# Identity products on TensorE inside the waits of a two-layer decoder

**Profiler page.** One profiled execution on the slowest core, in us unless ns is written; L12 is line 12 of the kernel. 1 busy time (PEld: TensorE's weight loads), 2 busy tenths in 40 slices (PEclk: granted clock), 3 DMA queues, 4 the chain that ended last, 5 costly groups with the idle time before them and its releaser, 6 DMA issues. The chain is left out here.

```text
span 3401.9 us, 46531 instructions
## 1 busy us (share of the span) xinstructions
PE 2700.0 (79%) x15976; PEld 1883.2 (55%) x15976; DVE 1824.6 (54%) x3935; ACT 1382.5 (41%) x3071; POOL 967.5 (28%) x952
## 2 busy tenths in 40 slices
PE   4879889963879889964878889855878899748994
PEld 2547466742547456732447556633456566538994
DVE  4653357743654457743654357644554467644555
ACT  4615255512624245413524355414423355315662
POOL 1016311212016312211026212211035222117773
PEclk8969889966979889966969889967978899968997
DMA  2004000000003000000003000000003000007774
GB/s 72 6 14 136 1 1 1 1 18 15 4 26 127 0 1 1 1 19 14 20 13 124 1 1 1 1 19 14 20 29 108 0 1 1 1 24 236 221 220 132
DMA packets 86782, 139.88 MB, mean 41 GB/s; under 512 B 30038, under 2 KB 49184, under 8 KB 85516
## 3 DMA queue, kind: packets, MB, share of 16 engines
q1 hardware_dynamic: 81116, 124.88, 11.8%
q0 software_dynamic: 5440, 12.10, 1.1%
HBM read 124.49 MB, written 12.60 MB: 40 GB/s over the span
## 5 line engine op out<-in xcount | busy, mean ns | idle before, releaser
L1779 POOL TENSOR_TENSOR work<-work,KF 128x512 f32<-128x512 f32 x160 | 202.5, 1265 | 711.8 <-PE ps L1836 710.6
L1859 PEld LDWEIGHTS ps<-W2B,work 128*128 128x128 f32 x2560 | 303.9, 195 | 124.9 <-ACT work L1983 91.5
L1103 PE MATMUL ps<-parts 128*128 128x512 f32 x1440 | 352.9, 407 | 23.2 <-DVE work L1277 15.6
L1859 PE MATMUL ps<-W2B,work 128*128 128x64 f32 x2560 | 325.8, 281 | 14.0 <-DVE work L2031 14.0
L1103 PEld LDWEIGHTS ps<-parts 128*128 128x128 f32 x1440 | 281.7, 197 | 97.1 <-issue 37.3
L1110 POOL TENSOR_TENSOR parts<-work,parts 128x256 fp32r<-128x256 f32 (+1 forms) x252 | 283.8, 1141 | 64.3 <-ACT parts L1553 43.2
L1983 ACT ACTIVATE work<-work 128x512 f32<-128x512 f32 x320 | 195.3, 630 | 217.4 <-DVE work L2053 217.3
L2053 DVE TENSOR_TENSOR work<-ps,TB 128x512 f32<-128x512 f32 x320 | 205.2, 682 | 94.5 <-PE ps L1849 93.8
L1849 PE MATMUL ps<-work,W1S 64*128 64x512 f32 x640 | 180.6, 640 | 17.1 <-DVE work L2053 17.1
L2041 DVE TENSOR_TENSOR work<-work 128x512 f32<-128x512 f32 x144 | 183.7, 1275 | 1.7
L263 ACT COPY XT<-ps 128x512 f32<-128x512 f32 x24 | 14.1, 586 | 410.6 <-PE ps L254 410.6
(11 more groups left out here) (294 smaller groups left out, 5399.6 us busy)
## 6 DMA issues: line engine op xcount, KB each, us to landing
work<-in_w_e_dram SPq DMA_DIRECT2D x184, 256.0 KB, 3.2
work<-in_w_e_dram SPq DMA_DIRECT2D x40, 768.0 KB, 4.4
work<-in_w_qkv_dram SPq DMA_DIRECT2D x4, 3072.0 KB
work<-gates_dram SPq DMA_DIRECT2D x32, 256.0 KB, 3.5
tokens_dram<-X SPq DMA_DIRECT2D x8, 512.0 KB, 4.4
work<-results_dram SPq DMA_DIRECT2D x8, 512.0 KB, 5.4
work<-in_x_dram SPq DMA_DIRECT2D x5, 512.0 KB, 5.7
R<-in_ctx_dram SPq DMA_DIRECT2D x4, 512.0 KB, 4.0
```

Source lines behind the costliest of these rows:

```text
L1103: last = pe.matmul(out, self.W[a][slot][:, at(k):at(k) + P], rhs(b, k), start=start and n == 1, stop=stop and n == 3 * len(ks))
L1779: pool.tensor_tensor(SC[:, 8 * g:8 * g + 8], SC[:, 8 * g:8 * g + 8], core.KF[:, v // 4:v // 4 + 8], ALU.add).then_inc(kf, 1)
L1859: last = pe.matmul(ps[5][:, o:o + 64], HG[:, (2 * n + hf) % 4, (3 - j) * P:(4 - j) * P], core.W2B[:, :], start=True, stop=True)
```

**Starting point.**

| | before |
|---|---|
| time, median of 3 runs | 3398.72 us (3395.66 to 3400.83) |
| the profiled execution, its own time | 3403.68 us |
| its span | 3401.9 us |
| mean granted TensorE clock | 0.851 |
| TensorE (PE) busy | 2700.0 us, 79% |
| VectorE (DVE) busy | 1824.6 us, 54% |
| ScalarE (ACT) busy | 1382.5 us, 41% |
| GpSimd (POOL) busy | 967.5 us, 28% |

**Reference program.**

```python
def _layernorm(x, axis=-1, eps=1e-05):
    m = jnp.mean(x, axis=axis, keepdims=True)
    v = jnp.var(x, axis=axis, keepdims=True)
    return (x - m) / jnp.sqrt(v + eps)
...
    # _L0_attn_ref: 16 heads of 16; amplitudes softplus(t)/rms, phases tanh -> sin, cos; softmax; Wo
    # _L0_xattn_ref, _L1_xattn_ref (mLSTM, 4 heads of 64):
        log_fg = jax.nn.log_sigmoid(fg)
        ...
        log_D = fg_mat + ig[..., None, :]
        max_log_D = jnp.max(log_D, axis=-1, keepdims=True)
        D = jnp.exp(log_D - max_log_D)
        ...
    # _L0_ffn_ref: top 2 of 8 silu experts and a shared one
    # _L1_attn_ref: 16 heads of 64, rope; the scores pass a small MLP (gelu) across heads:
        scores = scores + kerple[None] + refined
        scores = jnp.where(causal[None, None], scores, -jnp.inf)
        weights = jax.nn.softmax(scores, axis=-1)
    # _L1_ffn_ref: top 2 of 8 relu experts, routed
    x = _layernorm(x + _L0_attn_ref(x, ...), axis=-1)
    x = _layernorm(x + _L0_xattn_ref(x, ctx_1024, ctx_1024, ...), axis=-1)
    x = _layernorm(x + _L0_ffn_ref(x, ...), axis=-1)
    x = _layernorm(x + _L1_attn_ref(x, ...), axis=-1)
    x = _layernorm(x + _L1_xattn_ref(x, ctx_1024, ctx_1024, ...), axis=-1)
    x = _layernorm(x + _L1_ffn_ref(x, ...), axis=-1)
```

**Modification.** A helper `spare` issues bf16 products of the constant identity, 128 rows by 512 columns, into a PSUM bank that nobody reads at the time. Calls of it, with waits on semaphores that exist already, are put into TensorE's list in five phases. In the rope attention they stand ahead of `out(it - 1)`.

```diff
+def spare(core, pe, bank, n):
+    for _ in range(n):
+        pe.matmul(core.ps[bank][:, :], core.ident_bf[:, :], free(core.ident_bf[:, :], (0, TT), (1, P)), start=True, stop=True)
+
+def spare_in_norm(core, pe, norm, bank):
+    for t in range(TT):
+        pe.wait_ge(norm.var_ready, t + 1)
+        spare(core, pe, bank, 3)
+    pe.wait_ge(norm.rstd_ready, TT)
+    spare(core, pe, bank, 4)
+    pe.wait_ge(norm.x_ready, 2)
+    spare(core, pe, bank, 3)
@@ phase_attention: behind the projections
                 last.then_inc(proj, 1)
+            pe.wait_ge(raw, TT)
+            spare(core, pe, 0, 5)
+            pe.wait_ge(absph, TT)
+            spare(core, pe, 0, 6)
+            pe.wait_ge(lnp, 1)
+            spare(core, pe, 0, 5)
+            pe.wait_ge(lnp, TT)
+            spare(core, pe, 0, 7)
+            pe.wait_ge(amp_ready, TT)
+            spare(core, pe, 0, 10)
+            pe.wait_ge(ssq, 1)
+            spare(core, pe, 0, 3)
+            pe.wait_ge(rn, 1)
+            spare(core, pe, 0, 6)
+            pe.wait_ge(scaled, 1)
+            spare(core, pe, 0, 4)
             for t in range(TT):
                 pe.wait_ge(q3, t + 1)
@@ phase_attention: the first scores, and the end
             scores(1)
+            spare(core, pe, PB[2], 5)
...
                 last.then_inc(y, 1)
+            spare_in_norm(core, pe, norm, 0)
@@ mlstm: behind the gates, and the end
             last.then_inc(gates, 1)
+            spare(core, pe, 7, 5)
+            pe.wait_ge(absf, 1)
+            spare(core, pe, 7, 9)
+            pe.wait_ge(lnf, 1)
+            spare(core, pe, 7, 11)
             pe.wait_ge(rows, 1)
...
             values(NH - 1)
+            pe.wait_ge(taken, NH)
+            spare(core, pe, 7, 5)
+            pe.wait_ge(centred, NH)
+            spare(core, pe, 7, 5)
+            pe.wait_ge(hr, NH)
+            spare(core, pe, 7, 4)
+            spare_in_norm(core, pe, norm, 7)
@@ silu_experts: the end
             combine.pe(pe)
+            spare_in_norm(core, pe, combine.norm, 0)
@@ route
             last.then_inc(logits, 1)
+            pe.wait_ge(shifted, 1)
+            spare(core, pe, 4, 5)
+            pe.wait_ge(exped, 1)
+            spare(core, pe, 4, 8)
             pe.wait_ge(picked, 1)
...
             last.then_inc(counted, 1)
+            pe.wait_ge(slotted, 2)
+            spare(core, pe, 4, 24)
@@ rope_attention: behind the last group of a row tile, and the end
                 refine(it, last_group(it))
+                spare(core, pe, 2, 4)
+                pe.wait_ge(fa, base[it + 1])
+                spare(core, pe, 2, 5)
+                pe.wait_ge(mx, it + 1)
+                spare(core, pe, 2, 2)
                 if it >= 1:
                     pe.wait_ge(hs, 2 * base[it + 1] - 1)
                     out(it - 1)
...
             out(TT - 1)
+            pe.wait_ge(norm.var_ready, TT)
+            spare(core, pe, 0, 5)
+            pe.wait_ge(norm.x_ready, 2)
+            spare(core, pe, 0, 4)
```

**Estimate beforehand.** TensorE was taken to bound most of the kernel (79% busy), slowed by the low clock after waits. 124 us gained less 24 lost left 100, halved to 50: 3349 us predicted, range 3285 to 3402.

**Effect.** New time over old: 0.984, so faster.

| | before | after |
|---|---|---|
| time, median of 4 runs | 3399.77 us (3395.66 to 3404.06) | 3346.67 us (3339.73 to 3349.16) |
| ratio, 95% interval | | 0.984 (0.9821 to 0.986) |
| the profiled execution: span | 3401.9 us | 3347.3 us |
| mean granted TensorE clock | 0.851 | 0.919 |
| TensorE busy | 2700.0 us, 79% | 2885.1 us, 86% |

The change made the kernel faster by 1.6%. From the page after: TensorE's busy time, the same two lines of 40 slices as before, and the group of the spare products (columns: count, busy us, mean ns of one, idle time before them).

A forecast was written before the change was run, and what follows sets the result against it.

The forecast's parts named there:

- gross gain: Clock staying up behind gate chains, first softmax group and five norms: 31 us per sample, 124 us over four samples.
- the halving: Whole kernel: the 100 us left priced at half, 50 us, for too sparse spares and time ending in other engines' waits.
- Gate chains (mLSTM and attention): Behind the gate waits, per sample: 8.6 us removed in two mLSTM phases, 2.8 us in the attention's transposes.
- The softmax of the first row tile in the rope attention: First softmax group of the rope attention, at the low clock: half of its 9.39 us busy removed, 4.7 us per sample.
- Starts behind five norms: Work after five norms: about 3 us removed each, estimated by 1.91 against 1.02, 15 us per sample.
- The output projection behind the wait for the maxima: Rope attention: previous row tile's projection now waits for the maxima, ending near 1418.8, not 1416.84; 2 us in 12 places, 24 us.
- The way to the other side: Spares run at the low clock before real work: 4 to 5 us lost in 12 places, 3450 us; chance of slower 0.15.

**Why the prediction was right, and which of its terms were off.**

The forecast was 3349 us in a range from 3285 to 3402; measured were 3346.67. The main cause of the outcome is TensorE's granted clock. The busy products in the waits kept it at the high level for more of the work behind them: the time at the low level fell from 1014 to 542 us (worked out from the mean clocks 0.851 and 0.919 and the spans). With every spare product and wait in place, but each product cut to eight columns, the clock fell to 0.845 and the kernel took 3440.21 us, 1.35% more than before the change. So busy products gained some 100 us against idle ones in the same places, and the order of the list at the low clock lost some 46.

The mechanism was right, and it was luck that the number came this close. The forecast was a gross gain of 124 us, less 24 for the output projection of the rope attention, and the 100 left were halved to 50. With that projection put back ahead of the spare products the kernel took 3304.02 us against 3392.2 before, which makes the gross gain 88 us; in its new place it cost 34 us; 54 are left, about the whole gain measured. So the halving, which no row had given, stood for 36 us too much in the gross gain and 10 us too little in the cost.

**The gross gain, forecast 124 us over four samples, was 88.**

- Gate chains (mLSTM and attention), forecast 11.4 us per sample, 46 in all: with only their products the kernel gained 51 us. The two spreading products behind the mLSTM's gates went from 1.91 to 1.02 us as forecast. The first spreading to the first values shortened by some 1 to 3 us, not by 4.3; the rest came in the products with the values behind, which the forecast had not counted (27.2 to some 22 us in the second-layer phases with the gate chains' products alone). The transposes behind the attention's gate wait took 9.2 us in all in place of 10.7 to 11.5, so 1.5 to 2.3 us less per sample where 2.8 were forecast.
- The softmax of the first row tile in the rope attention, forecast 4.7 us per sample: maxima to the last product with V went from 10.77 to 7.6 us, and the next stretch of groups gained some 2 more, so about 5.5.
- Starts behind five norms, forecast 15 us per sample, 60 in all, from one price of 3 us: this term was too large. With the products of the norms alone 33 us were gained, and beside those of the gate chains the norms and the routing together brought 11 more by the medians (3340.96 us with the gate chains' products alone, 3329.96 with all but those of the row tiles); that is less than the 31 us between the shortest and the longest execution of the second kernel. In the profiled executions of these two the rope attention gained its 3 us per sample (1336.1 to 1324.9), but the mLSTM took 4.3 us more (507.5 to 511.8). The mLSTM's gate products did go from 7 to 8 us to 5.3, but the spare products at a phase's end delay its barrier by 0.6 to 1.3 us, and the silu experts hardly gained (455.8 to 454.7 us), as the forecast had said that they might.

**The output projection behind the wait for the maxima, forecast as 2 us in 12 places, 24 us.** The step was right in kind and too small. With the projection back ahead of the products the kernel took 34 us less than the change (3304 against 3338 us, which is the change's ratio of 0.984 on the 3392.2 us that the kernel before took on that chip), and the rope attention was 39.6 us shorter. The forecast had priced only the fourth row tile of one sample, where the projection had run at the low level before (6.30 us) and could win some of its wait back. It let it end 5.2 us behind the maxima, 1.5 us more than the 3.72 us that it takes, without naming what fills them. At the third row tile it had run at full clock, hidden behind VectorE's maxima; there its reader comes 4.1 us later after the maxima than before.

**The halving of what was left, 100 to 50 us.** It was to cover products too sparse for the clock and time lost in other engines' waits. The clock did stay low in places, and the silu experts gained nothing, but both belong to the gross gain of 88 us. The net gain was 53 us.

**The way to the other side, 3450 us.** Spare products that do not hold the clock and stand in front of the work: the terms given for it, 4 to 5 us in 12 places and 1 us in eight chains, add up to 56 to 68 us, so to 3455 us at the least. The eight-column kernel comes near that case and took 3440 us. Its products do not hold the clock, and the projection took 6.19 us behind the maxima, but they are too short to stand in the way themselves (0.21 us for the last two). The case did not come about because full-size products hold the clock for most of the work.

**What to carry to other kernels.**

Read the granted clock of the stretch right behind each long wait of TensorE; where it is at the low level and TensorE bounds that stretch, busy products in the wait can give back up to half of its busy time there. Put them behind the real work that is ready: one projection moved behind a wait cost 34 of the 88 us that the products could gain (3392 to 3304 us with it in its old place, 3338 in the new). Price each place on its own: the one price of 3 us for five norm starts held in the rope attention and not in the silu experts. Measure more than one execution, as one kernel here took 3300.51 us once and some 3330 three times.

**What the runs showed of the hardware.**

The clock fell while TensorE was working without a gap. Windows of 1 us of the kernel after, around the end of the last group of the fourth row tile, second sample:

```profile
core 0: us, PE busy (x) PEld busy (x) DVE busy (x) ACT busy (x) POOL busy (x), PEclk, DMA share, GB/s
1379.00:1380.00 1.00, 0.13 (x2) 0.17 (x2) 0.97 (x2) 0.02 (x1) 0.00 (x0) 1.00 0.00 0
1380.00:1381.00 1.00, 1.00 (x10) 1.00 (x11) 0.32 (x1) 0.00 (x0) 0.00 (x0) 1.00 0.00 0
1381.00:1382.00 1.00, 1.00 (x9) 0.93 (x9) 0.00 (x0) 0.00 (x0) 0.00 (x0) 0.77 0.00 0
1382.00:1383.00 1.00, 1.00 (x3) 0.30 (x2) 0.97 (x2) 0.00 (x0) 0.00 (x0) 0.50 0.00 0
...
1385.00:1386.00 1.00, 1.00 (x6) 0.63 (x5) 0.00 (x0) 0.00 (x0) 0.00 (x0) 1.00 0.00 0
```

A gap of 0.87 us between 1379 and 1380 was followed by dense work, and the level dropped inside it, at about 1381.5. At the third row tile the drop came right behind a gap, 3 us ahead of the first spare product at 1289.03:

```profile
1285.00:1286.00 1.00, 0.23 (x2) 0.26 (x3) 1.00 (x2) 0.00 (x0) 0.00 (x0) 0.98 0.00 0
1286.00:1287.00 1.00, 1.00 (x7) 1.00 (x6) 0.23 (x1) 0.00 (x0) 0.00 (x0) 0.50 0.00 0
```

So spare products put only behind the last real work come too late for such a drop, which is why 11 of them took 4.40 us at the third row tile. That the gaps caused the drops is not shown.

The same code lands at different levels. The stretch of products with the values in the first mLSTM of the kernel after, second and fourth sample:

```profile
939.00:961.50 22.50, 19.94 (x107) 14.37 (x106) 16.08 (x88) 4.48 (x14) 4.30 (x6) 0.93 0.00 1
...
2415.60:2444.40 28.80, 26.76 (x108) 18.33 (x107) 16.49 (x88) 4.49 (x14) 4.32 (x6) 0.68 0.00 1
```

It took 22.5 us at 0.93 and 28.8 us at 0.68, both behind the same spare products. What decides between the two was not tried, so it stays open; it moves the time of a phase by 6 us, more than the 4.3 us that the forecast gave to each mLSTM phase. With the gate chains' products alone the stretch took 21.6 to 22.1 us in all eight phases.

The mean duration of a record is not its cost. The group of spare products shows 432 ns each, yet in the gate chain 9 of them took 2.12 us together, 236 ns each, as their records overlap.
